# Two gatherings of expert rows merged with the stages that follow them

### What is the reference?

```python
x = x + _L0_ffn_ref(_layernorm(x), ...)            # experts: ends with two gathered rows per token
x = x + _L1_xattn_ref(ctx_1024, ctx_1024, _layernorm(x), fm_w, fm_b, fc_w, fc_b)
    # _feature_map: z = x @ fm_w.T + fm_b; concatenate([exp(z), exp(-z)]), on q, k and v
    # scores / sqrt(256), softmax, out @ fc_w.T + fc_b
x = x + _L1_ffn_ref(_layernorm(x), ...)            # ends with experts, two gathered rows per token
x = x + _L2_xattn_ref(_layernorm(x), ctx_1024)
    # sim of l2-normalised rows with l2-normalised context rows; the context row of the argmax is taken
x = x + _L2_ffn_ref(_layernorm(x), ...)            # fp4-quantised feed-forward
```

### What does the change do?

The gathering, the normalisation, and the preparation or comparison are one stage each. In the first, keys and values are prepared in VectorE's order between the additions, the norm is applied and tiles are turned by batch of four; the bias of the output (8.85 us on GpSimd) moves into the main loop's stage. In the second, ScalarE applies the norms and VectorE finds and adds the context rows a batch or two behind the gathering; the statistics and norm ahead of the feed-forward part are in the same stage. The variance comes from a second statistics instruction (bn_aggr) by tile. The old normalising stages n2, n5 and n6 go; the dummy matmuls (stay_busy) are placed anew. Sizes of the tiles and the expert blocks stay.

```diff
+    def feature_attention(tag, layer, wt, slot, NB, fp4, wo, bo):
+        SG = 2
         VD = HD * SG
...
+                @block.gpsimd
+                def _(pool):
+                    for n in range(T * TOP):
+                        if n >= RING:
+                            pool.wait_ge(used, n - RING + 1)
+                        pool.indirect_dma_start(got[:, n % RING, :], None, y_slots[0:NB * P, :], bass.IndirectOffsetOnAxis(
+                            ap=slot[n % TOP][:, n // TOP:n // TOP + 1], axis=0)).then_inc(rows_got[n % RING], 16)
+                @block.tensor
+                def _(pe):
+                    for g in range(QC):
+                        last = nc.tensor.matmul(kp[g // 2][:, g % 2, :], w.fm_signs[:, g % 2, :],
+                                                ctxT[:, g // 2].rearrange("p b l -> p (b l)"), start=True, stop=True)
+                    last.then_inc(k_made, 1)
+                    for b in range(B):
+                        for k in range(KC):
+                            last = nc.tensor.matmul(vp[b // 2][:, b % 2, k * P:(k + 1) * P], ctxT2[:, k, b].rearrange("p a l -> p (a l)"),
+                                                    w.fm[:], start=True, stop=True)
+                        last.then_inc(v_made, 1)
+                    fp4.turn(pe)
+                    pe.wait_ge(k_done, KC)
+                    for t in range(T):
+                        if t % TB == 0:
+                            if t == T - TB:
+                                pe.wait_ge(used, T * TOP - 2)
+                            stay_busy(kp[0][:].rearrange("p a c -> p (a c)"), 16)
+                        pe.wait_ge(xn_ready, t + 1)
+                        if t >= 2:
+                            pe.wait_ge(copied, t - 1)
+                        for k in range(KC):
+                            last = nc.tensor.transpose(tp[t % 2][:, k, :], xn[:, t, k * P:(k + 1) * P], ident)
+                        last.then_inc(turned, 1)
...
+                @block.scalar
+                def _(act):
+                    act.preload_act_table(ACT.Exp)
...
+                                                 scale=(1.0, -1.0)[s]).then_inc(v_exp, 1)
+                    act.preload_act_table(ACT.Sqrt)
+                    fp4.copy(act)
+                    for b in range(B):
+                        act.wait_ge(aggregated, (b + 1) * TB)
+                        nc.scalar.activation(root[:, b * TB:(b + 1) * TB], moments[:, b * TB:(b + 1) * TB, 1], ACT.Sqrt,
+                                             bias=eps[:, 0:1]).then_inc(rooted, 1)
+                        for t in range(b * TB, (b + 1) * TB):
+                            act.wait_ge(turned, t + 1)
+                            nc.scalar.copy(xnT[:, :, t * P:(t + 1) * P], tp[t % 2][:]).then_inc(copied, 1)
+                @block.vector
+                def _(dve):
+                    def add(t):
+                        for n in range(t * TOP, (t + 1) * TOP):
+                            dve.wait_ge(rows_got[n % RING], 16 * (layer * T * TOP // RING + n // RING + 1))
+                            if n:
+                                dve.wait_ge(used, n)
+                            nc.vector.scalar_tensor_tensor(x[:, t, :], got[:, n % RING, :], wt[n % TOP][:, t:t + 1], x[:, t, :],
+                                                           ALU.mult, ALU.add).then_inc(used, 1)
+                    def statistics(t):
+                        dve.wait_ge(used, (t + 1) * TOP)
+                        nc.vector.bn_stats(st6[:, t, :], x[:, t, :]).then_inc(counted, 1)
+                    def aggregate(t):
+                        dve.wait_ge(counted, t + 1)
+                        nc.vector.bn_aggr(moments[:, t, :], st6[:, t, :]).then_inc(aggregated, 1)
+                    def invert(b):
+                        dve.wait_ge(rooted, b + 1)
+                        nc.vector.reciprocal(rstd[:, b * TB:(b + 1) * TB], root[:, b * TB:(b + 1) * TB]).then_inc(inverted, 1)
+                    def apply(t):
+                        dve.wait_ge(inverted, t // TB + 1)
+                        nc.vector.tensor_scalar(xn[:, t, :], x[:, t, :], moments[:, t, 0:1], rstd[:, t:t + 1],
+                                                ALU.subtract, ALU.mult).then_inc(xn_ready, 1)
+                    def key(b, g):
+                        nc.vector.tensor_tensor(kd[:, b, g], bcast(kT[:, g, b, :], 1, HQ), bcast(const("head4"), 2, L), ALU.mult)
+                    def value(b):
+                        dve.wait_ge(v_exp, SG * (b + 1))
+                        nc.vector.tensor_tensor(vd[:, b], vt[:, b].rearrange("p (r a) d -> p r a d", a=2),
+                                                bcast(bcast(const("parity"), 1, PAIRS), 3, VD), ALU.mult)
...
+                    dve.wait_ge(k_scaled, 1)
+                    for t in range(T):
+                        add(t)
+                        if t >= 1:
+                            statistics(t - 1)
+                        if t >= 2:
+                            aggregate(t - 2)
+                        key(t // QC, t % QC)
+                        if 4 <= t < 4 + B:
+                            value(t - 4)
+                        if t % TB == 2 and t > TB:
+                            invert(t // TB - 1)
+                            for j in range(TB):
+                                apply((t // TB - 1) * TB + j)
+                    statistics(T - 1)
+                    aggregate(T - 2)
+                    aggregate(T - 1)
+                    invert(B - 1)
+                    for t in range(T - TB, T):
+                        apply(t)
...
+                @block.gpsimd
+                def _(pool):
+                    nc.gpsimd.tensor_tensor(x[:], x[:], bcast(bo[:], 1, T), ALU.add).then_inc(biased, 1)
...
+                        dve.wait_ge(biased, 1)
...
+            if follow is not None:
+                follow(wt, slot, NB)
+                return
...
+    def nearest_context(tag, layer, wt, slot, NB):
...
+                    def roots(k, b):
+                        act.wait_ge(aggregated[k], (b + 1) * TB)
+                        nc.scalar.activation(root[k][:, tiles(b)], moments[k][:, tiles(b), 1], ACT.Sqrt, bias=eps[:, 0:1])\
+                            .then_inc(rooted[k], 1)
+                    def apply(k, b):
+                        act.wait_ge(shifted[k], b + 1)
+                        for t in range(b * TB, (b + 1) * TB):
+                            nc.scalar.activation(xn[:, t, :], x[:, t, :], ACT.Identity, bias=shift[k][:, t:t + 1],
+                                                 scale=rstd[k][:, t:t + 1]).then_inc(xn_ready[k], 1)
+                    def copy_rows(b):
+                        for t in range(b * TB, (b + 1) * TB):
+                            act.wait_ge(turned, t + 1)
+                            nc.scalar.copy(xnT[:, :, t * P:(t + 1) * P], tp[t % 2][:]).then_inc(copied, 1)
+                            if t >= 2:
+                                act.wait_ge(squared, t - 1)
+                            nc.scalar.activation(sq[:, t % 2, :], xn[:, t, :], ACT.Square, accum_out=ss[:, t:t + 1])\
+                                .then_inc(squared, 1)
+                        act.wait_ge(squared, (b + 1) * TB)
+                        nc.scalar.activation(rt[:, tiles(b)], ss[:, tiles(b)], ACT.Sqrt).then_inc(ss_rooted, 1)
+                    def copy_hot(b):
+                        act.wait_ge(hot_turned, b + 1)
+                        if b >= 2:
+                            act.wait_ge(picked, (b - 1) * 2)
+                        nc.scalar.copy(ohT[b % 2][:], hot_bank[:]).then_inc(hot_copied, 1)
...
+                        roots(0, b)
+                        if b >= 1:
+                            copy_hot(b - 1)
+                        apply(0, b)
+                        copy_rows(b)
+                        if 1 <= b < B - 1:
+                            roots(1, b - 1)
+                            apply(1, b - 1)
+                    roots(1, B - 2)
+                    copy_hot(B - 1)
+                    apply(1, B - 2)
+                    roots(1, B - 1)
+                    apply(1, B - 1)
...
+                    def invert(k, b):
+                        dve.wait_ge(rooted[k], b + 1)
+                        nc.vector.reciprocal(rstd[k][:, tiles(b)], root[k][:, tiles(b)]).then_inc(inverted[k], 1)
+                        dve.wait_ge(inverted[k], b + 1)
+                        nc.vector.scalar_tensor_tensor(shift[k][:, tiles(b)], moments[k][:, tiles(b), 0], -1.0, rstd[k][:, tiles(b)],
+                                                       ALU.mult, ALU.mult).then_inc(shifted[k], 1)
+                    def find(b):
+                        dve.wait_ge(ss_rooted, b + 1)
+                        nc.vector.tensor_scalar(rt[:, tiles(b)], rt[:, tiles(b)], L2_EPS, None, ALU.max).then_inc(step, 1)
+                        dve.wait_ge(step, b * 2 + 1)
```

(136 more changed lines are left out.)

129 lines of the change are left out of this document (44 added, 85 removed).

### Where does the old version spend its time?

The page is one execution under the profiler, slowest core; times in us unless marked ns, Lnnn a source line. Parts: engine busy times, 40 slices in busy tenths (PEclk is TensorE's granted clock), DMA queues, the critical chain, the costliest instruction groups (busy, mean ns, idle before and its releaser), DMA issues. The chain is left out here.

```text
span 1945.6 us, 33734 instructions
## 1 busy us (share of the span) xinstructions
PE 1602.0 (82%) x11559; PEld 1171.9 (60%) x11591; DVE 996.2 (51%) x2447; ACT 448.5 (23%) x1001; POOL 395.8 (20%) x651
## 2 busy tenths in 40 slices
PE   4888999999539968699979899176997688899990
PEld 2654888888428954355544555054665564799980
DVE  5454344444366666766646333467886456222223
ACT  1331111111124422255632111032221232101100
POOL 1002111111340001111112233501220200222216
PEclk9898999999778989899999999688999899899995
DMA  3205888889310002533205122300000001799984
GB/s 115 52 2 171 300 299 299 299 299 296 118 40 1 0 1 83 133 112 105 80 23 170 35 82 77 91 10 0 1 0 0 1 2 44 234 328 322 320 265 132
DMA packets 163105, 240.41 MB, mean 124 GB/s; under 512 B 20032, under 2 KB 110464, under 8 KB 162880
## 3 DMA queue, kind: packets, MB, share of 16 engines
q1 hardware_dynamic: 152832, 211.34, 33.3%
q0 software_dynamic: 10176, 27.80, 5.4%
HBM read 208.93 MB, written 30.15 MB: 123 GB/s over the span
## 5 line engine op out<-in xcount | busy, mean ns | idle before, releaser
L1309 DVE TENSOR_REDUCE l1a_nm<-l1a_sc 128x1 f32<-128x512 f32 (+3 forms) x256 | 107.3, 483 | 53.6 <-PE l1a_sc L1445 53.6
L2049 PE MATMUL e0b_gp<-e0b_xT,e0b_wgu 128*128 128x128 f32 x936 | 114.9, 279 | 1.8 <-DVE e0b_hT L2119 1.3
L2049 PEld LDWEIGHTS e0b_gp<-e0b_xT,e0b_wgu 128*128 128x128 f32 x936 | 107.4, 192 | 14.5 <-issue 12.3
L2070 PE MATMUL e0b_yp<-e0b_wd,e0b_hT 128*128 128x256 f32 x468 | 115.1, 388 | 0.6 <-issue 0.6
L1589 POOL DMA_INDIRECT e_got<-y_slots,e_slot x96 | 90.8, 946 | 104.9 <-issue 104.6
L2100 ACT ACTIVATE e0b_sg<-e0b_gp 128x640 f32<-128x640 f32 x78 | 33.5, 481 | 286.1 <-PE e0b_gp L2049 286.1
L2070 PEld LDWEIGHTS e0b_yp<-e0b_wd,e0b_hT 128*128 128x128 f32 x468 | 82.6, 189 | 21.9 <-issue 13.9
L2049 PE MATMUL e0b_up<-e0b_xT,e0b_wgu 128*128 128x128 f32 x780 | 93.5, 275 | 0.0
L2049 PEld LDWEIGHTS e0b_up<-e0b_xT,e0b_wgu 128*128 128x128 f32 x780 | 90.2, 192 | 0.0
L1609 DVE SCALAR_TENSOR_TENSOR x<-e_got,e_wt,x 128x256 f32<-128x256 f32 x96 | 46.5, 485 | 81.5 <-DMA e_got<-y_slots,e_slot 74.8
L2049 PE MATMUL e3b_gp<-e3b_xT,e3b_wgu 128*128 128x128 f32 x624 | 78.7, 280 | 8.0 <-DMA e3b_wgu<-in_L_ffn_W 7.5
(11 more groups left out here) (553 smaller groups left out, 3456.1 us busy)
## 6 DMA issues: line engine op xcount, KB each, us to landing
e3b_wgu<-in_L_ffn_W SPq DMA_DIRECT2D x78, 512.0 KB
e0b_wgu<-in_L_ffn_gate_proj SPq DMA_DIRECT2D x39, 704.0 KB
e0b_wgu<-in_L_ffn_up_proj SPq DMA_DIRECT2D x39, 704.0 KB
e0b_wd<-in_L_ffn_down_proj SPq DMA_DIRECT2D x39, 640.0 KB
e3b_wd<-in_L_ffn_W SPq DMA_DIRECT2D x39, 512.0 KB
x_rows<-xn SPq DMA_DIRECT2D x3, 2048.0 KB, 8.3
l_parts<-l1p_split SPq DMA_DIRECT2D x16, 384.0 KB, 3.1
l_stack_k<-l_parts SPq DMA_DIRECT2D x48, 128.0 KB
```

What stands on the lines that cost most here:

```text
L1309: nc.vector.tensor_reduce(nm[:, g % 2, q, i:i + 1], sc[q], AX_X, ALU.max, negate=True).then_inc(max_done, 1)
L2049: last = nc.tensor.matmul(dst[:, f, :], wgu[j][:, k, at + f * P:at + (f + 1) * P], xT[j][:, k, :], start=(k == 0), stop=(k == KC - 1))
L2070: last = nc.tensor.matmul(yp[:], hT[j][0:FW[f], f, :], wd[j][0:FW[f], f, :], start=(f == 0), stop=(f == FC - 1))
```

### How long did it take before?

| what | number |
|---|---|
| measured time, median of 3 | 1950.19 us |
| time of the profiled execution, and its span | 1947.5 us, 1945.6 us |
| granted TensorE clock, mean of the span | 0.927 |
| first gathering, last addition starts / its statistics end | 553.41 / 554.56 us |
| first matmul of the main loop of the feature attention starts | 585.43 us |
| granted clock, 566 to 600 us and 600 to 716 us | 0.70 and 1.00 |
| spread of keys (L501 x16, 569.93 us on), scaling (L505), spread of values (L512) | 10.45, 2.29, 2.49 us |
| second gathering, last addition starts | 1269.04 us |
| comparison with the context starts | 1281.36 us |
| next normalisation starts (L320) | 1311.92 us |
| feed-forward part of layer 2, first VectorE instruction | 1328.21 us |
| ScalarE, 128x256 square / its accumulator read / copy to xnT | 0.40 / 0.19 / 0.37 us |
| VectorE: 16 statistics; 16 applications of the norm (1311 to 1325 us) | 5.33; 5.26 us |

### Did it help?

The edit saved 1.6% of the run time.

The changed kernel takes 1919.08 us (median of 4 runs, 1917.95 to 1920.63), against 1951.47 us for the kernel before in the same runs: ratio 0.9836, 95% interval 0.9801 to 0.987. The profiled execution took 1920.63 us with a span of 1918.6 us, 27.0 us less than the 1945.6 us span before. The kernel before varies more (1944.54 to 1957.63), so the stages are compared by the traces.

The account below looks back on a forecast made before the run. GpSimd's pace, one indirect DMA about every 1.25 us, was taken to bound both gatherings, so only the stretches behind them shrink. Gains of about 23 and 22 us sum to 45: 1950 - 45 = 1905; predicted 1906 us, range 1893 to 1922.

Parts of the forecast that it names:

- the first stretch: Last addition's end (553.9 us) to the feature attention's main loop (585.4 us): 31.5 us, forecast to gain about 23 us.
- The last addition: First gathering: VectorE's load rises from 20.4 to some 41 us, so its last addition comes about 3 us later.
- The spread of keys: First gathering: preparing the keys adds 10.5 us to VectorE's load of 20.4 us.
- The tail from the last addition's end to the main loop: First stage: last statistics, one root, four norms, turns and the barrier remain behind the gathering, about 7 us.
- The clock term: Feature attention's main loop: TensorE starts it warmer, which gives back 2 us of its halved first matmuls.
- The second stretch: Second gathering's last addition's end to the feed-forward part: 58.7 us, forecast to gain 22 us.
- 58.7 us before, about 37 us after: From the second gathering's last addition's end to the feed-forward part, a serial chain through all engines shrinks to about 37 us.
- the plan of two batches found and added under the gathering: Second gathering: context rows of two batches are found and added under it, leaving a tail of about 37 us.
- The part of batch 2: Tail of the second stage: comparison of batch 2, ahead of the dummy matmuls, about 12 us.
- What follows the dummies: Second tail: turns, copies, squares 5 us; find 3; pick, context addition, second statistics 6; root and four norms 3.
- The dummies' term: Second tail: 24 dummy matmuls ahead of batch 3's turns, behind batch 2's picks in TensorE's order, 7.5 us.
- The strongest way to end slower: Both gatherings: VectorE waits for roots and comparisons, 25 us in each, giving 1955 us; slower by over 1%: 0.01.

### Why was the prediction inside its range and wrong in one half?

**The main cause.** The change gains mostly through its first half. With only the first merge the kernel took 1923.4 us against 1947.4 before in the same runs, 24.0 us less, and the full change took 1919.08 against 1951.47. The second merge, which overlaps more work, takes 93.6 us for a stretch of 100.7 us before, because one batch at a time goes round a loop of TensorE, ScalarE and VectorE that takes 15.0 us at half clock (one-hot turns at 1254.02 and 1268.97), and 24 dummy matmuls, without use but for TensorE's clock, stand in its last round.

**The time.** 1906 us was forecast with a range of 1893 to 1922, and faster by over 1% with a chance of 0.96. It was 1919.08 us: faster, near the upper end. A gain of 45 us was forecast, 23 from the first stretch and 22 from the second; 32 us were measured, 27.0 in the profiled spans. That the time lies inside the range is in part luck: the first stretch gave 23.5 and the second stage 7.1, 3.4 were lost between them, and 1950 less the 27.2 us that the trace shows at the feed-forward part is 1923.

**The first stretch was right, partly by terms that cancel.** The gathering stays at GpSimd's pace, the preparation hides under it, and the main loop starts 23.5 us earlier. The last addition was forecast 3 us later and starts 0.9 us later (554.3 instead of 553.41). The spread of keys was priced at 10.5 us, from a row of 16 instructions with 10.45 us in sum. One of the 16 took 5.42 us and the median is 0.41: the long one stood beside a GpSimd addition that ended with it. In the changed kernel, with no such addition beside them, the 16 take 0.38 to 0.42 us each, 5 to 6 us in all. The tail from the last addition's end to the main loop, forecast at 7 us, is 7.1 (554.8 to 561.88). In it 16 dummies took 5.06 us ahead of batch 3's turns; those began at 559.54, although the first of batch 3's norms had begun at 556.63. What the stretch would be without these dummies was not tried. The clock term, 2 us given back by a warmer start, was mis-sized and is partly undone: the first two groups give 0.91 (2.04 to 1.13 us) and 1.79 (3.78 to 1.99 us), and the lead of 23.5 us at the loop's start grows to 26.8 at its last score group (669.89 instead of 696.64). At the loop's end the clock had fallen, the last eight projection matmuls took 3.78 us instead of 1.99, and the lead is 24.1 us, so 0.6 us of the term is left. This last loss comes and goes between runs: in the kernel with only the second stage's order changed, whose loop has the same code, the same eight took 1.99 us.

**The second stretch failed at the step "58.7 us before, about 37 us after".** This sum had two errors. First, it let the last addition come on time: the plan of two batches found and added under the gathering counted VectorE's work and not its waits or its bunching. From the first issue to the last addition's start 41.5 us became 48.7, though the last gather is issued 39.5 us after the first. VectorE has a search in its order that waits for TensorE's comparison, and additions whose rows have landed stand behind it. Second, the tail is 44.4 us from the last addition's end and not 37. The part of batch 2 was priced at 12 us up to the dummies; they begin at 1274.41, 17.8 us after the last addition's end. Of this, 2.8 us pass while TensorE is still at batch 1's picks (until 1259.46): of the two batches, the second was found under the gathering but added only behind it. Another 3.6 us are the half clock, as the granted clock was 0.50: batch 2's comparison took 3.68 us and its picks 3.78, where these took 1.84 (64 matmuls in 7.36 us) and 1.99 us before, when dummies stood between the steps and the clock was 1.00 over the comparison stage. What follows the dummies was priced at 17 us and took 19.75 (1281.24 to 1300.99).

**The dummies' term was right.** They were forecast at 7.5 us in TensorE's order behind batch 2's picks, and took 7.00. With them taken out the tail from the last addition's start was 38.8 us instead of 44.9, 6.1 less, and the kernel took 1913.73 us.

**What the rest is made of.** With dummies spread over TensorE's waits instead, the clock in the tail was 0.77, the tail 34.4 us and the kernel 1903.82 us. With the order alone changed, batch 3 turned and compared while batch 2 is searched, the clock stayed at 0.50, the tail was 32.9 us and the kernel 1907.12 us. Order and clock each shorten the same chain, by 5.9 and 4.4 us beyond the dummies; they were not tried together. Two kernels with the same code in this stage differed by 2.6 us, so the second figure is the weaker one.

The late last addition is less settled. VectorE's waits for TensorE's comparison and picks before it add up to 3.4 us, against none in the kernel before, so at most 3.4 of the 7.2 us are such waits. With the mean clock raised from 0.50 to 0.74 under the gathering they were 2.4 us, and the last addition came 1.3 us earlier. At least 3.8 us have another cause. The likeliest is VectorE's own work, which is bunched at the end: in the 20.1 us before the last addition it was busy for 15.7, and in the last 21.0 us of the kernel before for 10.7. This cause is argued and not shown; no kernel with VectorE's work spread otherwise under the gathering was run.

**The strongest way to end slower**, waits inside both gatherings that outweigh the savings, is there in the second stage (3.4 us of waits in 7.2 us of stretch) and small in the first (0.9 us); its price of 25 us in each was far too high.

### What carries over to other kernels?

Count a fused stage as a loop between engines and measure the length of one round, not only the load of each engine: here 15 us for each batch were spent in a ring of short steps while no engine was full, and turning and comparing the next batch ahead of this batch's picks gave 5.9 us in the tail with the same work. When work is moved under a slow gathering, TensorE's work gets sparse (busy for 19.5 of 48.7 us here, at a granted clock of 0.50); look at the clock of that window before pricing its steps from rows at the upper clock. Look at the median and the longest of a group of equal instructions before pricing it by its sum. Dummy matmuls belong where the engine waits anyway: in the order of a chain they cost nearly what they last, here 6.1 us for 7.0.

### What did the runs show of the hardware?

A VectorE instruction stood until a GpSimd one beside it was done. In the kernel before, this is the tile view of the key spread (durations min/median/max in ns), and then the timeline's bias addition beside it:

```profile
L501 DVE TENSOR_TENSOR a_kd<-a_kT,consts x16: 410/412/5418, 569.9 to 580.0; 128x256 f32<-128x256 f32 x16
```

```profile
566.21 8.85 POOL L476 TENSOR_TENSOR x<-x,s_L_xattn_fc_b 128x4096 f32<-128x4096 f32 x1 [14.59 <-SPq L436]
```

The first spread starts at 569.93 and, at 5.42 us, ends at 575.35; GpSimd's addition ends at 575.06, and the median of the 16 is 0.41. The four VectorE additions at 568.25, beside the same GpSimd instruction but with one of their inputs in PSUM, took 0.42 us each. In another attention of this kernel GpSimd adds from 33.52 to 42.35 us, and of the spreads from 38.22 us on, with a median of 0.28, one took 4.27 us. In the changed kernel, where no GpSimd addition runs beside them, the same 16 take 0.38 to 0.42 each. The Trainium skill, "SBUF — State Buffer", section "Who interferes with whom", states that a VectorE instruction with two SBUF inputs contends with a GpSimd instruction that reads SBUF, and that the order of issue decides which of two that contend is the one to block; this trace agrees, as GpSimd's addition began at 566.21 us and the spread, which stood, at 569.93.

TensorE's clock: 24 dummies back to back, begun at the lower level after sparse work, took 7.00 us, and ended at the upper one: the weight loads ahead of them come 0.43 us apart at first, and the last 15 take 3.12 us. The 16 comparison matmuls that began 2.7 us after their end, behind eight turns with gaps, still took 3.25 us, against 3.68 at the lower level and 1.84 at the upper: the raised clock was mostly gone when the longest work that it was meant for came. In the kernel with only the order changed, the granted clock stayed at 0.50 over all 32.9 us of the tail, though TensorE was busy for 24.65 us of them.
